# Square, rest of tanh and cubic in this order on VectorE, the clip of h on VectorE, and the order of pairs of waits, in the scan of two coupled recurrences

### What does this kernel compute?

```python
def _derivative(q, p, drive, coupling, bias):
    i_couple = jnp.tanh(q) @ coupling.T
    dq = q - q ** 3 / 3.0 - p + drive + i_couple + bias
    dp = EPSILON * (q + ALPHA - BETA * p)
    return (dq, dp)

def _rk4_step(q, p, drive, coupling, bias):
    dq1, dp1 = _derivative(q, p, drive, coupling, bias)
    dq2, dp2 = _derivative(q + 0.5 * DT * dq1, p + 0.5 * DT * dp1, drive, coupling, bias)
    dq3, dp3 = _derivative(q + 0.5 * DT * dq2, p + 0.5 * DT * dp2, drive, coupling, bias)
    dq4, dp4 = _derivative(q + DT * dq3, p + DT * dp3, drive, coupling, bias)
    q_next = q + DT / 6.0 * (dq1 + 2 * dq2 + 2 * dq3 + dq4)
    p_next = p + DT / 6.0 * (dp1 + 2 * dp2 + 2 * dp3 + dp4)
    q_next = jnp.clip(q_next, -CLAMP, CLAMP)
    p_next = jnp.clip(p_next, -CLAMP, CLAMP)
    return (q_next, p_next)
```

### Which lines change?

`square` moves from ScalarE to VectorE and becomes the first operation of the substep there; `cubic` comes right after `tanh_rest` (at i = 0 it stood behind `hidden_rest`); the clip of h moves from GpSimd to VectorE, behind the sum of i = 3; and in six places two (or three) waits ahead of one instruction change their order.

```diff
--- before.py
+++ after.py
@@ -1127,16 +1127,16 @@
                 if t or i:
                     pool.wait_ge(terms_ready, 4 * t + i)
                 TT(scaled[:], coef[:, i], h_i, ALU.mult).then_inc(scaled_ready, 1)
-                pool.wait_ge(scaled_ready, 4 * t + i + 1)
-
                 if i == 0:
+                    pool.wait_ge(scaled_ready, 4 * t + 1)
                     if t > 0:
                         pool.wait_ge(clipped, t)
                     q_pair = rec[:, row(t), q_at(0), :].unsqueeze(1).broadcast_to([P, 2, W])
                 else:
-                    pool.wait_ge(state_ready, 4 * t + i)
                     if i == 3:
                         pool.wait_ge(third_ready, t + 1)
+                    pool.wait_ge(state_ready, 4 * t + i)
+                    pool.wait_ge(scaled_ready, 4 * t + i + 1)
                     first = THIRD if i == 3 else q_at(0)
                     q_pair = rec[:, row(t), first:q_at(i) + 1:q_at(i) - first, :]
                 TT(rec[:, row(t), base_at(i):base_at(i) + 2, :], scaled[:], q_pair, ALU.add).then_inc(terms_ready, 1)
@@ -1149,10 +1149,6 @@
                     if t > 0:
                         pool.wait_ge(third_ready, t)
                     TS(run_third[:], run[:], 1.0 / 3, None, ALU.mult).then_inc(run_third_ready, 1)
-                if i == 3:
-                    pool.wait_ge(sum_ready, 4 * t + 4)
-                    TS(rec[:, row(t + 1), q_at(0) + 1, :], rec[:, row(t), LAST + 1, :], KAPPA * (CLAMP + SHIFT),
-                       -KAPPA * (CLAMP - SHIFT), ALU.min, ALU.max).then_inc(h_clipped, 1)
 
             def cell(t, i):
                 pass
@@ -1184,9 +1180,6 @@
                     act.wait_ge(state_ready, 4 * t + i)
                 q = rec[:, row(t - 1), LAST, :] if i == 0 and t > 0 else rec[:, row(t), q_at(i), :]
                 nc.scalar.activation(th[:], q, ACT.Tanh).then_inc(tanh_ready, 1)
-                if i == 0 and t > 0:
-                    act.wait_ge(clipped, t)
-                nc.scalar.activation(sq[:], rec[:, row(t), q_at(i), :], ACT.Square).then_inc(sq_ready, 1)
                 if i % 2 == 0:
                     last_weights(2 * (t - LAST_FROM) + i // 2)
 
@@ -1274,9 +1267,9 @@
 
                 steps = slice(group * FILL_STEPS, (group + 1) * FILL_STEPS)
                 at = group * FILL_STEPS % DRIVE_STEPS * 4 * W
-                pe.wait_ge(drive_ready, 4 * (group * FILL_STEPS // DRIVE_STEPS) + 4)
                 if group > 0:
                     pe.wait_ge(state_ready, 4 * FILL_STEPS * group)
+                pe.wait_ge(drive_ready, 4 * (group * FILL_STEPS // DRIVE_STEPS) + 4)
                 for n, d in enumerate((drive_hi, drive_mid, drive_lo)):
                     nc.tensor.matmul(ps[:, FIELD_BANK, at:at + 4 * W * FILL_STEPS], ident[:],
                                      d[:, steps, :].unsqueeze(2).broadcast_to([P, FILL_STEPS, 4, W]),
@@ -1487,6 +1480,14 @@
                 TT(th_mid[:].rearrange("p (c b) -> p c b", c=2), th[:].rearrange("p (c b) -> p c b", c=2), th_hi,
                    ALU.subtract).then_inc(mid_ready, 1)
 
+            def square(t, i):
+
+                if i > 0:
+                    dve.wait_ge(state_ready, 4 * t + i)
+                elif t > 0:
+                    dve.wait_ge(clipped, t)
+                TT(sq[:], rec[:, row(t), q_at(i), :], rec[:, row(t), q_at(i), :], M).then_inc(sq_ready, 1)
+
             def cubic(t, i):
 
                 dve.wait_ge(sq_ready, 4 * t + i + 1)
@@ -1504,8 +1505,8 @@
 
             def state(t, i):
 
+                dve.wait_ge(field_ready, 4 * t + i + 1)
                 dve.wait_ge(sum_ready, 4 * t + i + 1)
-                dve.wait_ge(field_ready, 4 * t + i + 1)
                 STT(out=rec[:, row(t), q_at(i + 1), :], in0=field(t, i), scalar=A[i], in1=rec[:, row(t), sum_at(i), :], op0=M,
                     op1=AD).then_inc(state_ready, 1)
                 if i == 3:
@@ -1513,10 +1514,16 @@
                     TS(rec[:, row(t + 1), q_at(0), :], rec[:, row(t), LAST, :], CLAMP, -CLAMP, ALU.min, ALU.max)\
                         .then_inc(clipped, 1)
 
+            def clipped_h(t):
+
+                dve.wait_ge(sum_ready, 4 * t + 4)
+                TS(rec[:, row(t + 1), q_at(0) + 1, :], rec[:, row(t), LAST + 1, :], KAPPA * (CLAMP + SHIFT),
+                   -KAPPA * (CLAMP - SHIFT), ALU.min, ALU.max).then_inc(h_clipped, 1)
+
             def third(t):
 
+                dve.wait_ge(state_ready, 4 * t + 2)
                 dve.wait_ge(run_third_ready, t + 1)
-                dve.wait_ge(state_ready, 4 * t + 2)
                 STT(out=rec[:, row(t), THIRD:THIRD + 2, :], in0=rec[:, row(t), q_at(2):q_at(2) + 2, :], scalar=2.0 / 3,
                     in1=run_third[:], op0=M, op1=AD).then_inc(third_ready, 1)
 
@@ -1549,8 +1556,8 @@
                 TT(diff[:], hidden[:, :, t, :], n_out[:], ALU.subtract).then_inc(diff_ready, 1)
 
             def update(t):
+                dve.wait_ge(t_z_ready, t + 1)
                 dve.wait_ge(diff_ready, t + 1)
-                dve.wait_ge(t_z_ready, t + 1)
                 STT(out=e[:], in0=t_z[:], scalar=1.0, in1=diff[:], op0=AD, op1=M).then_inc(e_ready, 1)
 
             def per_feature(scales, width):
@@ -1668,6 +1675,8 @@
             for now in range(S + LAG):
                 t = now - LAG
                 for i in range(4):
+                    if now < S:
+                        square(now, i)
                     if 4 * now + i == slots["hn", 0, 0]:
 
                         dve.wait_ge(weights_done, DECAY + H // 2)
@@ -1687,11 +1696,13 @@
                         if i == 2:
                             third(now)
                         tanh_rest(now, i)
+                        cubic(now, i)
                     if t >= 0 and i == 0:
                         hidden_rest(t)
                     if now < S:
-                        cubic(now, i)
                         sums(now, i)
+                        if i == 3:
+                            clipped_h(now)
                     if t >= 0:
                         after(t, i)
                     elif 4 * now + i < 4 * (S // DRIVE_STEPS - 1):
```

### What did one profiled run look like?

How to read it: one execution, slowest core, us unless ns; L and a number is a source line. 1 busy time by engine, 2 the same in 40 slices (tenths; PEclk the granted TensorE clock), 3 DMA queues, 4 the chain that set the end, 5 groups by cost and what they waited for, 6 DMA issues and landing times.

```text
span 752.2 us, 41925 instructions; the slowest of 8 cores (747.4 to 752.2 us)
## 1 busy us (share of the span) xinstructions
PE 608.8 (81%) x15947; PEld 526.6 (70%) x15947; DVE 588.6 (78%) x3793; ACT 294.4 (39%) x1638; POOL 365.9 (49%) x1557
## 2 busy tenths in 40 slices
PE   5766895578989889888888889999998888988733
PEld 1333474467888788787787888888888877887621
DVE  3887675888888888887787788877777888887645
ACT  2333512334645335534343344443334433433221
POOL 2344257555555555555555555545545555552030
PEclk9655755555555555555555555555555555555555
DMA  7920000000000000000000000000000000000000
GB/s 184 303 76 2 1 1 1 3 3 5 5 4 5 4 4 5 4 5 4 4 5 5 4 4 4 5 3 5 4 5 5 4 5 4 4 3 12 2 1 7
DMA packets 5038, 13.48 MB, mean 18 GB/s; under 512 B 1116, under 2 KB 2468, under 8 KB 4708
## 3 DMA queue, kind: packets, MB, share of 16 engines
q1 hardware_dynamic: 4836, 10.80, 5.0%
HBM read 10.53 MB, written 0.26 MB: 14 GB/s over the span
## 4 chain that ended last, share of the span: by engine, by line
DVE 37%; PE 30%; issue 9%; ACT 5%; POOL 1%; DVEq 1%; POOLq 0%
PE s_ps L1291 12%; PE s_ps L1310 7%; DVE r_rec L1509 7%; DVE r_rec L1501 5%; DVE r_rec L1493 5%; DVE r_th_mid L1487 4%; ACT r_th L1186 4%; PE s_ps L1380 2%; DVE r_rec L1520 2%; DVE c_e L1554 2%; DVE r_rec L1513 2%; PE s_ps L1930 2%; PE s_ps L1281 1%; PE s_ps L1419 1%; DVE c_n_in L1544 1%
## 5 line engine op out<-in xcount | busy, mean ns | idle before, releaser
L1291 PE MATMUL s_ps<-r_th,w_c_mid 128*128 128x2 bf16 x2048 | 178.1, 171 | 64.0 <-ACT r_th L1186 62.2
L1186 ACT ACTIVATE r_th<-r_rec 128x4 f32<-128x4 f32 x512 | 105.9, 207 | 267.9 <-DVE r_rec L1509 259.4
L1291 PEld LDWEIGHTS s_ps<-r_th,w_c_mid 128*128 128x128 bf16 x2048 | 136.7, 105 | 92.8 <-ACT r_th L1186 88.7
L1291 PE MATMUL s_ps<-r_th,w_c_hi 128*128 128x2 bf16 x2048 | 166.9, 165 | 0.0
L1129 POOL TENSOR_TENSOR r_scaled<-r_coef,r_rec 128x8 f32<-128x8 f32 x512 | 104.0, 203 | 108.9 <-DVE r_rec L1501 96.9
L1310 PE MATMUL s_ps<-hidden,w_hh_hi 128*128 128x2 bf16 x1536 | 145.6, 165 | 3.0 <-DVE hidden L1526 2.9
L1142 POOL TENSOR_TENSOR r_rec<-r_scaled,r_rec 128x8 f32<-128x8 f32 x512 | 108.4, 212 | 75.9 <-DVE r_rec L1509 27.0
L1310 PE MATMUL s_ps<-hidden,w_hh_mid 128*128 128x2 bf16 x1536 | 145.3, 165 | 0.0
L1291 PEld LDWEIGHTS s_ps<-r_th,w_c_hi 128*128 128x128 bf16 x2048 | 142.4, 108 | 0.2
L1310 PE MATMUL s_ps<-c_h_mid,w_hh_hi 128*128 128x2 bf16 x1536 | 134.6, 165 | 0.0
L1291 PE MATMUL s_ps<-r_th_mid,w_c_hi 128*128 128x2 bf16 x2048 | 126.8, 166 | 1.4 <-DVE r_th_mid L1487 0.8
(11 more groups left out here) (336 smaller groups left out, 1575.3 us busy)
## 6 DMA issues: line engine op xcount, KB each, us to landing
l_w<-in_w_gate_up SPq DMA_DIRECT2D x1, 1408.0 KB, 20.2
g_w_f<-in_gate_w SPq DMA_DIRECT2D x1, 768.0 KB, 8.6
g_w_f<-in_up_w SPq DMA_DIRECT2D x1, 768.0 KB, 10.2
g_w_f<-in_down_w SPq DMA_DIRECT2D x1, 768.0 KB, 12.2
g_ih<-in_w_ih SPq DMA_DIRECT2D x1, 768.0 KB, 13.2
c_w<-in_w_hh SPq DMA_DIRECT2D x1, 768.0 KB, 15.3
l_qkv<-in_w_qkv SPq DMA_DIRECT2D x1, 768.0 KB, 22.1
l_w<-in_w_down SPq DMA_DIRECT2D x1, 704.0 KB, 21.6
```

The source lines that it names most:

```text
L1186: nc.scalar.activation(th[:], q, ACT.Tanh).then_inc(tanh_ready, 1)
L1291: return nc.tensor.matmul(out[:, n * B:(n + 1) * B], w[:, m, n * P:(n + 1) * P], x[:, m], start=False, stop=True, skip_group_check=True)
```

### How long did it take before?

| | before |
|---|---|
| device time, median of 3 runs | 754.39 us (753.79 to 754.49) |
| span of the profiled execution, slowest core (core 3) | 752.2 us |
| spans of the 8 cores | 747.4 to 752.2 us |
| PE (TensorE matmul) busy | 608.8 us, 81% |
| DVE (VectorE) busy | 588.6 us, 78%, 3793 instructions |
| ACT (ScalarE) busy | 294.4 us, 39%, 1638 instructions |
| POOL (GpSimd) busy | 365.9 us, 49%, 1557 instructions |
| mean granted TensorE clock | 0.526 on core 3; 0.50 from 160 to 700 us |

### Did it help?

Slower: a run takes 4.1% more time than it did.

The changed kernel takes 784.24 us (median of 4 runs, 783.57 to 784.81) against 754.09 us before: a ratio of 1.0406, 95% interval 1.0391 to 1.0421, so 30 us slower.

The account below looks back on a forecast made before the run. It took the field, not square, cubic or GpSimd, to set the ring of 512 substeps. Its terms, -15 + 5 + 4 + 1 = -5 us, gave 749 us, 739 to 762 in 8 cases of 10.

Parts of the forecast that it names:

- The step that failed: VectorE, where weight preparation already crowds it: one more operation of 0.08 us costs perhaps 1 us in all.
- The gain of the new order of waits: State update at i = 1 and 2, where the field still comes last: exchanging the waits gains 256 x 0.06 = 15 us.
- the same price on GpSimd: Released by the same update, ScalarE with one wait starts at 401.01, GpSimd with the late wait second at 401.12.
- The cost at i = 0: Square waits for the clip, low-part matmuls move by 0.10 us; less the 0.06, +0.04 x 128 = 5 us.
- The clip of h at i = 3: On VectorE it waits for the sum and pushes the GRU's update and the state update: +0.03 x 128 = 4 us.
- the field (the matmul's result) sets the ring and the sum has slack: State update: sum ready at 401.72, 0.15 us before the update; low-part matmuls end at 401.75, so the field sets the ring.
- The way given for a slower end: Exchange of waits gives nothing, costs at i = 0 (0.10 us) and i = 3 stay: about 771 us; slower 0.30.

### Why was the prediction wrong?

The forecast was 749 us (739 to 762), 5 us faster; the kernel ended at 784.24 us, 30 us slower. The main cause is the square on VectorE. With the square put back on ScalarE and everything else as changed, the kernel took 755.71 us, 1.0052 of the 751.74 us that the kernel before took beside it; against the changed kernel's 1.0406 that is 26.7 us. Most of this comes from the square's wait, not its work: a spare operation of the same shape in the same place, which waits only for its own predecessor, cost 6.5 us (763.43 us beside 753.34), which leaves 20.2 us.

Below, i is the number of the substep in its step (0 to 3), and a time with a plus sign is the start of an operation after the start of the state update ahead of it. A side operation is one of the weight preparation, the feed-forward layer or the last layers that stands on VectorE ahead of the rest of tanh; a plain substep has none.

- **The step that failed: apart from i = 0, the forecast put the square at "perhaps 1 us in all", and only "where weight preparation already crowds VectorE".** It took the square for a slot of 0.08 us in a few substeps. But the square stands first in a queue that is worked off in order, and it can't start before the state update has ended, 0.20 us after the update's start. Side operations that had started at +0.08, in the shadow of the update and of tanh, now start at +0.28, and with them move the rest of tanh (+0.44 to +0.62 at i = 3), the cubic and the sum. There are 220 such substeps at i = 1, 2 and 3, not a few; they became 27.5 us longer. By "Perfetto Trace Analysis" of the Trainium skill, section Sequencer Loop, an instruction is pushed into its engine's queue and waits there for its semaphores. The trace agrees, and shows besides that on VectorE what stands behind a waiting operation stays behind: in all 220 the first side operation starts 0.08 us or more after the square, never before it.
- **The gain of the new order of waits, 0.06 us at i = 1 and 2, 15 us in all.** In plain substeps it was nearly right: 1.05 to 1.00 and 1.01 us. But the forecast priced all 256 after a plain one though 141 have a side operation; in place of -15 us they gave +7.4. The forecast also read the same price on GpSimd. There the exchange gained nothing: the terms start 0.14 to 0.15 us after the end of the state update before and 0.16 after at i = 1 and 2 (medians): GpSimd's own product, which they also wait for, ends 0.01 to 0.02 us after the update there, and its wait now stands second.
- **The cost at i = 0, +5 us.** Measured 5.2 us, but by luck. The square, the new hidden state and the rest of tanh did start where the forecast put them, at +0.40, +0.48 and +0.55. They are not what made the substep longer: with the square back on ScalarE the rest of tanh was at +0.43 again and i = 0 still took 1.11 us. The sum sets the update there. Its wait had stood first and now stands second, which costs 0.06 us, where the forecast had subtracted 0.06 us as a gain.
- **The clip of h at i = 3, +4 us.** In plain substeps the net came out as forecast (1.05 to 1.09 us), but out of two larger terms: with the clip put back on GpSimd they took 0.98 us, so the clip costs 0.11 us and the new order of waits had gained back a part of it. With a side operation i = 3 went from 1.05 to 1.27 us, of which the clip is 0.12. On the whole kernel the clip put back took off 6.7 us (776.06 us), since it made i = 0 longer by 0.04 us.
- **The reading that the field (the matmul's result) sets the ring and the sum has slack.** True before at i = 1, 2 and 3, where the update started 0.15 us after the sum's end, and ended by the change itself; at i = 0 the sum ended only 0.04 us before the update and had no slack even before. The wait that stands second is the dear one, whichever it is. On the kernel before, the new order alone shortened i = 1, 2 and 3 by 0.05 us and lengthened i = 0 by 0.10 us, 0.06 of it by the order itself, for 748.65 us against 751.74. With the old order kept for the state update at i = 0 it was 743.78 us against 753.34. "Perfetto Trace Analysis" of the Trainium skill, section Identifying Dependency Chains, says that an instruction that waits on several engines may get EventSemaphore instructions ahead of it. The trace has 512 of them for the state update. With the sum's wait moved there, the update starts 0.27 us after the sum's start in the median of every i but 3 (where the clip stands between), and each delay of the sum passes straight into the substep. So the exchange of waits took away the slack that could have hidden part of the square.
- **The way given for a slower end (the exchange of waits gives nothing, 771 us)** is not what happened: the exchange did give its 0.05 us at i = 1, 2 and 3.

How much of the 20.2 us of waiting the old order of the update's waits would have hidden was not tried. Moving the square behind the side operations, directly ahead of the rest of tanh, gave back only 7.8 us (774.7 us): there it takes its slot in front of the rest of tanh, and the cubic waits for its end.

### What carries over to other kernels?

In an in-order queue the place of an operation is priced by its wait more than by its work: before putting one first, look at what used to start in the shadow of the operation it waits for, and count the stretches that have such side work, not only the plain one. Of two waits, put the later producer first, but decide it for each place in the loop where the order of arrival differs, and look again when another change shifts the arrivals. A path that has slack in the old profile has it only as long as nothing of the same change makes that path dearer.

### What did the runs show of the hardware?

- A small VectorE operation takes about 0.16 us, and an independent one starts 0.08 us after it; a dependent one with a single wait starts about 0.03 to 0.04 us after its end.
- A late wait that stands second in the source costs about 0.06 us more on VectorE than one that stands first (0.27 against 0.21 us from the sum's start to the state update).
- "VectorE: DVE Perf Modes" of the Trainium skill, section Rules for kernel authors, advises for chained operations to minimize their number, not the semaphores. Here a wait weighed more: one added operation in each substep cost 6.5 us, and letting it wait for the state update at the head of the queue another 20.2 us.
- Seen, not explained: GpSimd's second operation on the terms took 0.212 us in the mean before and 0.237 us after, with the same shape.
